# Cross-attention contexts on four quarters of the array, and other banks for the out products

### Which function is being tuned?

```python
kv_r = rope(kv_c)                                        # (b, 64, 64)
q_r = einsum('bshq,hqr->bhsr', rope(hidden_q @ Wq.T @ w_kc_q), W_qr)
scores = einsum('bhsr,bhlr->bhsl', q_r, einsum('bld,hdr->bhlr', kv_r, W_kr))
attn = softmax(scores)
ctx_c = einsum('bhsl,bld->bhsd', attn, kv_r)             # the contexts
ctx = einsum('bhsd,hkd->bhsk', ctx_c, w_kc_kv)           # (b, s, 16*128)
x = x + ctx @ Wo.T                                       # the last two are folded into one weight, wop
```

### Which lines change?

The contexts of batches 3 to 7 become four products of 256 columns each: each row half of the array multiplies the left 256 columns into its own output half (bank 7) and the right 256 columns into the other half (bank 1), and VectorE copies them out in two copies. Those of batches 0 to 2 become two parts in bank 7, each two products of 256 columns; the first part (0,) is issued ahead of the transposes and scores of its step, the second (1,) after them. The out products use banks 0, 4, 0, 0 (blocks 0 to 2) and 0, 4, 5, 3 (block 3) and their waits follow. The folded weight's halves are laid out to match. The expert stage's first products wait for the last context copy in place of an out sum.

```diff
--- before.py
+++ after.py
@@ -318,8 +318,8 @@
             sem("keysT_ps"), sem("keysT"), sem("fold_ps"), sem("fold_high"), sem("fold_low"))
         s_oTp, s_oT, s_wpp, s_wp, s_wkp, s_wk = (
             sem("outsT_ps"), sem("outsT"), sem("out_fold_ps"), sem("out_fold"), sem("key_fold_ps"), sem("key_fold"))
-        c_kvc, c_kvt, c_kvr, c_kvTp, c_kvT, c_rm0 = (
-            sem("kv_c"), sem("kvt"), sem("kvr"), sem("kvT_ps"), sem("kvT"), sem("rope_first"))
+        c_kvc, c_kvt, c_kvr, c_kvTp, c_kvT, c_rm0, c_ctx0 = (
+            sem("kv_c"), sem("kvt"), sem("kvr"), sem("kvT_ps"), sem("kvT"), sem("rope_first"), sem("context_part"))
         c_proj, c_rm, c_ropeG, c_ropeV, c_lat, c_qb = (
             sem("c_proj"), sem("c_rm"), sem("c_ropeG"), sem("c_ropeV"), sem("c_lat"), sem("c_qb"))
         c_sum, c_inv, c_exn, c_ctxv, c_cn, c_co, c_xc = (
@@ -379,7 +379,8 @@
         yr_pair = [y[:, :, :].rearrange("p t (h f two) -> p (t h) f two", f=8, two=2) for y in yr]
         yr_head = [y[:, :, :].rearrange("p t (h d) -> p (t h) d", d=HD) for y in yr]
         rope_tiles = lambda blk: range(AHEAD if blk else 0, 12)
-        out_bank = lambda blk, t: bank[(0, 1, 4, 5 if blk == 3 else 0)[t]]
+        out_bank = lambda blk, t: bank[(0, 4, 5, 3)[t] if blk == 3 else (0, 4, 0, 0)[t]]
+        context_banks = lambda b: (bank[7], bank[1] if b > 2 else bank[7])
         OUT_AT = {6: 0, 8: 1, 10: 2}
         pos_bank = lambda b: bank[1] if b < 3 else bank[7]
         LAT_AT = [{4: 0, 7: 1, 11: 2}] + [{6: 0, 8: 1, 11: 2}] * 3
@@ -645,8 +646,8 @@
                 w.wait_ge(s_wp, g)
                 for q in range(2):
                     for h2 in range(2):
-                        h = 2 * q + h2
-                        last = mm(e, bank[4][64 * h2:64 * h2 + 64, q * D:(q + 1) * D], wkv_s[:, 4 * g + h, :], woT[:, g % 2, h, :], True, True)
+                        h, at = 2 * q + h2, 64 * (h2 ^ (g > 1))
+                        last = mm(e, bank[4][at:at + 64, q * D:(q + 1) * D], wkv_s[:, 4 * g + h, :], woT[:, g % 2, h, :], True, True)
                 last.then_inc(s_wpp, 1)
 
             def first_norm_T(c):
@@ -749,15 +750,23 @@
                 w.wait_ge(s_xtl, 10 + 2 * min(blk + 1, 3))
                 transposes(e, [(bank[6][:, q * P:(q + 1) * P], ex[b % 4][:, q * P:(q + 1) * P]) for q in range(4)]).then_inc(s_exT, 1)
 
-            def contexts(blk, b):
+            def contexts(blk, b, parts=(0, 1)):
+
                 i = 8 * blk + b
                 w.wait_ge(s_exs, 32 + i + 1)
                 w.wait_ge(c_cn, i)
                 w.wait_ge(r_route, RK * (blk - 1) + 5 if blk else 0)
-                for odd in range(2):
-                    rows = slice(64 * odd, 64 * odd + 64)
-                    last = mm(e, bank[7][rows, :], kvr[rows, b, :], ssb[b % 2][rows, :], True, True)
-                last.then_inc(c_ctxv, 1)
+                if b > 2:
+                    w.wait_ge(c_rm, 12 * (blk + 1) + AHEAD if blk < 3 else 48)
+                    w.wait_ge(r_route, RK * blk)
+                if parts == (1,):
+                    w.wait_ge(c_ctx0, 3 * blk + b + 1)
+                for part in parts:
+                    for odd in range(2):
+                        rows, at = slice(64 * odd, 64 * odd + 64), 64 * (odd ^ part)
+                        last = mm(e, context_banks(b)[part][at:at + 64, 256 * part:256 * part + 256], kvr[rows, b, :],
+                                  ssb[b % 2][rows, 256 * part:256 * part + 256], True, True)
+                last.then_inc(c_ctxv if 1 in parts else c_ctx0, 1)
 
             def norm_T(blk, k):
                 w.wait_ge(s_xhat, 9 + blk + 1)
@@ -768,14 +777,13 @@
 
             def cross_out(blk, t, part):
                 w.wait_ge(c_cn, 8 * blk + 2 * t + 2)
-                w.wait_ge(s_ex, 32 + 8 * blk + 7 if t == 2 else 32)
-                w.wait_ge(r_route, RK * blk if t else 0)
-                if blk < 3:
-                    w.wait_ge(c_rm, 12 * (blk + 1) + AHEAD)
-                    w.wait_ge(c_xc, 4 * blk + 1 if t == 3 else 0)
-                else:
-                    w.wait_ge(c_rm, 48)
-                    w.wait_ge(s_ex, 64 if t == 3 else 32)
+                w.wait_ge(c_rm, 12 * (blk + 1) + AHEAD if blk < 3 else 48)
+                if t == 1 or (blk == 3 and t == 2):
+                    w.wait_ge(s_ex, 32 + 8 * blk + 7)
+                elif blk == 3 and t == 3:
+                    w.wait_ge(s_ex, 64)
+                elif t > 1:
+                    w.wait_ge(c_xc, 4 * blk + (1, 3)[t - 2])
                 for n in range(4 * NP // 8 * part, 4 * NP // 8 * (part + 1)):
                     last = mm(e, out_bank(blk, t)[:, 0:D], qc[:, n, t * P:(t + 1) * P], wop[:, n, :], n == 0, n == NP - 1)
                 if part:
@@ -836,11 +844,15 @@
                 if blk < 3:
                     half_products(blk + 1, 0)
                 for s in range(12):
+                    if 4 <= s < 7:
+                        contexts(blk, s - 4, (0,))
                     if 3 <= s < 11:
                         cross_weights_T(blk, s - 3)
                     if s < 8:
                         cross_scores(blk, s)
-                    if s >= 4:
+                    if 4 <= s < 7:
+                        contexts(blk, s - 4, (1,))
+                    elif s >= 7:
                         contexts(blk, s - 4)
                     if s == (5, 1)[blk == 3] and blk:
                         route_step(blk - 1, 12)
@@ -858,7 +870,7 @@
             def gate_up(i, at):
                 w.wait_ge(t_xl, i + 1)
                 w.wait_ge(t_gu, i - 1)
-                w.wait_ge(c_xc, min(14 + i, 15))
+                w.wait_ge(c_cn, 32)
                 w.wait_ge(w_lo, E)
                 for k in range(KD):
                     cols = bass.ds(at + 2 * F * k, 2 * F)
@@ -1361,7 +1373,13 @@
             def context_out(blk, b):
                 i = 8 * blk + b
                 w.wait_ge(c_ctxv, i + 1)
-                e.tensor_copy(qc[:, :, b * 64:(b + 1) * 64], bank[7][:, :].rearrange("p (n s) -> p n s", s=S)).then_inc(c_cn, 1)
+                if b > 2:
+                    for part in range(2):
+                        last = e.tensor_copy(qc[:, 4 * part:4 * part + 4, b * 64:(b + 1) * 64],
+                                             context_banks(b)[part][:, 256 * part:256 * part + 256].rearrange("p (n s) -> p n s", s=S))
+                    last.then_inc(c_cn, 1)
+                else:
+                    e.tensor_copy(qc[:, :, b * 64:(b + 1) * 64], bank[7][:, :].rearrange("p (n s) -> p n s", s=S)).then_inc(c_cn, 1)
 
             def norm_T(blk, k):
                 w.wait_ge(s_xth, 10 + 2 * blk + k + 1)
```

### What does the profiler show before the change?

How to read it: one execution, slowest core, us unless ns; L and a number is a source line. 1 busy time by engine, 2 the same in 40 slices (tenths; PEclk the granted TensorE clock), 3 DMA queues, 4 the chain that set the end, 5 groups by cost and what they waited for, 6 DMA issues and landing times.

```text
span 731.0 us, 14957 instructions
## 1 busy us (share of the span) xinstructions
PE 654.5 (90%) x5522; PEld 477.2 (65%) x5522; DVE 526.2 (72%) x1223; ACT 331.0 (45%) x991; POOL 242.6 (33%) x219
## 2 busy tenths in 40 slices
PE   3786999998899999899989999999979899998770
PEld 2565777777787757567566676666646688887660
DVE  4998889996566879649895598946877846543562
ACT  1476789997660025401343013521267455543430
POOL 1112000000008436434176442772536000303454
PEclk9998899996999999999999999999989999999895
DMA  8799900000000000000001200011081233534454
GB/s 295 165 377 420 417 11 2 2 1 2 1 17 15 1 1 1 2 14 1 2 1 44 73 1 2 1 59 44 5 264 52 66 95 93 154 109 122 135 154 145
DMA packets 49894, 61.52 MB, mean 84 GB/s; under 512 B 15520, under 2 KB 42400, under 8 KB 49568
## 3 DMA queue, kind: packets, MB, share of 16 engines
q1 hardware_dynamic: 45088, 50.88, 20.9%
q0 software_dynamic: 3072, 8.39, 3.7%
q10 hardware_dynamic: 1664, 1.31, 0.6%
HBM read 29.37 MB, written 31.20 MB: 83 GB/s over the span
## 4 chain that ended last, share of the span: by engine, by line
PE 69%; DVE 15%; ACT 7%; issue 5%; DMA 2%; another core or an unknown queue 1%; POOL 1%; ACTq 0%; POOLq 0%; DVEq 0%
PE bank L355 59%; PE bank L364 10%; DVE m L1104 6%; DVE qmax L1347 2%; DVE csum L1356 2%; ACT kbd L1508 2%; DMA lncol<-in_L_attn_ln_kv_b 1%; ACT vbd L1494 1%; DVE wlo L1377 1%; POOL gb L1825 1%; ACT ex L1518 1%; DVE qc L1364 1%; ACT xth L1474 0%; ACT ex L1630 0%
## 5 line engine op out<-in xcount | busy, mean ns | idle before, releaser
L1104 DVE TENSOR_TENSOR m<-bank,cst 128x512 f32<-128x512 f32 x192 | 120.4, 681 | 32.5 <-PE bank L355 31.3
L1775 POOL TENSOR_TENSOR r<-m,m 128x512 f32<-128x512 f32 x80 | 104.4, 1328 | 118.5 <-DVE m L1104 95.2
L1630 ACT ACTIVATE ex<-bank,nmax 128x64 f32<-128x64 f32 x256 | 55.8, 333 | 59.0 <-DVE nmax L1350 59.0
L355 PE MATMUL bank<-xth,wbh 128*128 128x512 f32 x192 | 79.9, 416 | 2.8 <-DVE m L1104 2.8
L355 PE MATMUL bank<-xtl,wbh 128*128 128x512 f32 x192 | 75.2, 392 | 0.0
L355 PE MATMUL bank<-xth,wbl 128*128 128x512 f32 x192 | 75.2, 392 | 0.0
L1617 ACT ACTIVATE qc<-bank 128x512 f32<-128x512 f32 x32 | 17.4, 595 | 104.7 <-PE bank L355 104.7
L355 PEld LDWEIGHTS bank<-wop,qc 128*128 128x128 f32 x256 | 47.2, 192 | 25.9 <-issue 20.2
L355 PE MATMUL bank<-wop,qc 128*128 128x256 f32 x256 | 63.2, 393 | 0.0
L355 PE MATMUL bank<-r,wqk 64*64 64x512 f32 x512 | 57.7, 594 | 0.0
L1518 ACT ACTIVATE ex<-bank,nmax 128x64 f32<-128x64 f32 x256 | 54.2, 356 | 2.8 <-DVE nmax L1006 2.7
(11 more groups left out here) (217 smaller groups left out, 1499.4 us busy)
## 6 DMA issues: line engine op xcount, KB each, us to landing
slots<-cst SPq DMA_DIRECT2D x1, 13312.0 KB, 44.1
xs<-slots SPq DMA_DIRECT2D x46, 128.0 KB
slots<-ys SPq DMA_DIRECT2D x46, 128.0 KB
slots<-cst SPq DMA_DIRECT2D x1, 5120.0 KB, 50.4
wo_s<-in_L_xattn_Wo SPq DMA_DIRECT2D x1, 2048.0 KB, 17.8
wq_s<-in_L_xattn_Wq SPq DMA_DIRECT2D x1, 2048.0 KB, 11.5
wraw<-in_L_ffn_Wg SPq DMA_DIRECT2D x8, 256.0 KB, 4.9
wraw<-in_L_ffn_Wu SPq DMA_DIRECT2D x8, 256.0 KB, 5.1
```

What stands on the lines that cost most here:

```text
L355: return e.matmul(o, l, r, start=start, stop=stop, skip_group_check=True)
L1104: last = e.tensor_tensor(m4[n % 2][m][:, :].rearrange("p (b s) -> p b s", s=S), products[half][:, :].rearrange("p (b s) -> p b s", s=S), t ...
L1630: last = e.activation(ex[b % 4][:, (2 * n + odd) * 64:(2 * n + odd + 1) * 64], score_banks(b)[odd][:, n * 64:(n + 1) * 64], ACT.Exp, bias= ...
L1775: last = e.tensor_tensor(rope[n % 6][half][:, :], m4[n % 2][first][:, :], m4[n % 2][second][:, :], op)
```

### How fast was the old version?

| what | value |
|---|---|
| median of 3 runs | 724.44 us (723.49 to 727.57) |
| profiled execution | 732.79 us, span 731.0 us |
| TensorE matmul (PE) busy | 654.5 us, 90% |
| VectorE (DVE) busy | 526.2 us, 72% |
| ScalarE (ACT) busy | 331.0 us, 45% |
| GpSimd (POOL) busy | 242.6 us, 33% |
| chain that ended last | PE 69%, DVE 15%, ACT 7%, issue 5% |
| contexts (ssb,kvr, 64x512 outputs) | 128 MATMUL, median 592 ns |
| context copies (DVE, L1364) | 32, median 682 ns |

### What did the forecast say?

TensorE was taken to bound steps 7 to 11 of each attention stage, and VectorE's weight split the end of block 3. The terms -6.4 + 3.1 + 1.0 = -2.3 us gave 722.1 us, range 718.4 to 726.2.

### Did it help?

The edit cost 0.57% of the run time.

The changed kernel took 732.18 us (median of 42 executions, 727.75 to 735.84), the kernel before 728.62 us in the same comparison (42 executions). The ratio is 1.0057, with a 95% interval of 1.0037 to 1.0076: slower by some 4.1 us (0.0057 x 728.6), where 2.3 us less was forecast. Every ratio here is formed from the executions of both kernels without the few slow ones, such as one of 1574 us, so it is not quite the quotient of the two medians (1.0049).

What follows compares the result with a forecast made beforehand.

Steps and rivals of the forecast that it cites:

- the gain of a step: Steps 7 to 11 of each attention stage: a context as four quarter-array products takes about 0.43 us less of TensorE.
- the order: Batches 0 to 2, blocks 0 to 2: transposes and scores come after the wait for VectorE's copy, 1.0 us lost per block.
- I take 1.0 us lost there: Block 3: later scores push VectorE's queue by some 1.5 us, split copies add a little; 1.0 us lost in all.
- a shift of VectorE's queue of 1.5 us: Block 3: later scores, over two steps without query products to fill them, push VectorE's queue by some 1.5 us.
- the sentence on the other side: Steps 5 and 6, every block: stalls grow to 2.5 us each, clock falls, 727.5 us; slower by over 0.5% had chance 0.13.
- 6.4 us gained in blocks 0 to 2: Blocks 0 to 2: shorter contexts in five batches gain 2.15 us a block, 6.4 us in all.
- the other banks meet no new wait that lasts: Out products of the attention stages: moving them to other banks brings no lasting new wait, so no time was charged.

### Why was the prediction wrong?

- **The main cause.** The change issues the first half of a context, in batches 0 to 2, ahead of the transposes and scores of its step, and that half waits for VectorE's copy of the context before, so that the scores, which VectorE needs for its next maximum, come later too. TensorE idles, and its clock may fall behind the idle time. With both halves put behind the scores and all else of the change kept, the kernel took 722.34 us against 726.27 us before (ratio 0.9944); with them early it was 1.0057. So the early half costs 0.0113, some 8 us, and the rest of the change gains 0.0056, some 4 us.
- **Right: the gain of a step.** Four quarter-array products were put at 0.43 us less than two half-width ones. A context took 0.59 us of TensorE and not 1.01, 0.42 us less. (The forecast does not work out its 0.43; one round of 512 columns saved is 0.46 us by its own rows.) The Trainium skill, page "TensorEngine Tiling (Array Packing)", section "Gotcha 1: PSUM Pressure", says that different row tiles can't use one PSUM bank at the same time, by which a context would have been serial before, and its gain larger. The kernel before differs: its two row halves wrote to bank 7 in different partitions, and four instructions of 512 columns took 1.01 us, while the latents (the query products q_r), which work on all four quarters, took 3.66 us for 32, 0.46 us a round of four. One after another, four rounds would be 1.8 us. The measurement decides: they ran two at a time, and the gain is that of going from two rounds of 512 columns to two of 256.
- **Right for the order, without its clock: blocks 0 to 2.** The order was put at 1.0 us a block, 3.1 us for the three (the product is 3.0). Where the clock held it cost 0.93, 1.00 and 0.90 us over the kernel with both halves behind the scores, and 1.32 and 1.27 us in blocks 0 and 2 when it was put alone on the kernel before. With the early halves in blocks 0 to 2 alone the ratio was 0.9982 against 0.9944 without them, 2.8 us, but with overlapping intervals. In profiles in which the clock fell behind the wait, the three blocks were 4.8 us (clock fallen in two of them) and 6.15 us (in all three, the changed kernel) longer. So the term was right for what it counted, and left out the clock.
- **Wrong: "I take 1.0 us lost there", for block 3.** With the early halves in block 3 alone the ratio was 1.0028 against 0.9944 without, 6.1 us. The prediction reckoned a shift of VectorE's queue of 1.5 us, partly made good at the end. The shift alone was larger: in the changed kernel's profile, in which the clock held over both waits, block 3 took 71.55 us, and 68.64 us with both halves behind the scores, 2.9 us. There is no query product in block 3 to fill the waits, so TensorE idled 2.1 us in step 5 and 1.7 to 2.2 us in step 6. From the scores of step 4 to those of step 7 it took 12.25 us at full clock and 15.99 us where the clock fell (0.65 on average), against 10.55 us before, at 0.85. Little was made good at the end, as the last weight is split behind the same copies in VectorE's queue: it was done at 570.09 us, 0.3 us ahead of the expert stage's first product.
- **Wrong: the clock was left to the sentence on the other side.** No term of the sum has it. That sentence named the delayed loop and the fallen clock, 727.5 us, which is 3.1 us above the kernel before as it then stood (724.44 us); measured were some 4.1 us (732.18 us beside 728.62 us). Its condition, 2.5 us in steps 5 and 6 of every block, was met nowhere in full: step 5's wait was 0.20 to 0.23 us in blocks 0 to 2 and 2.07 us in block 3, so that its price came near is in part luck. In block 0 the granted clock was 0.52 for 3.5 us after 2 us of idle time. In block 3 of the kernel with early halves there alone it was 0.51 from 541 to 551 us, from behind the first of the two waits on; with transposes of a constant added to keep TensorE busy, it was 0.98 and block 3 took 72.15 us in place of 74.33 us. The Trainium skill, page "TensorE: Matmul & The Clock Gate", section "What's actually happening", says that the slow clock is the default state and that activity releases it; the trace agrees, as added work made the stage shorter.
- **Too large: 6.4 us gained in blocks 0 to 2.** The kernel without the early halves gained 0.0056, 4.1 us (1.8 to 6.4 us by its interval). Its profile shows 1.81 us in block 0 and 0.93 us in block 2, where 2.1 us each was forecast; block 1's 2.86 us contains a half-clock stretch of the kernel before. Two parts in one bank took 1.25 to 1.30 us in place of 1.01 us there, in three steps of each of these blocks. And "the other banks meet no new wait that lasts" missed 0.38 us in blocks 1 and 2: bank 1 still holds the routing's positions when the first four-quarter context wants it.
- **What stays open.** Filling the idle time of blocks 0 to 2 kept the clock up there (260.11 us for the three in place of 263.43 us) and yet did not make the kernel faster (ratio 1.0072), as block 3 took 74.72 us in place of 71.55 us. Whether the one brings about the other or they fell together by chance was not settled. The profiled execution of the changed kernel (727.12 us) was shorter than all its timed ones (727.75 us and more), so its 71.55 us may be the exception. So the clock's part of the loss in blocks 0 to 2 has no timed number, and neither has its part in block 3: there the ratios with and without the added work (0.9970 and 1.0028) have overlapping intervals, and only the profiles tell them apart. The measured terms, -4.1 us for the rest of the change, 2.8 us for the early halves in blocks 0 to 2 and 6.1 us in block 3, add up to 4.8 us, beside the 4.1 us of the comparison.

### What carries over to other kernels?

A product that must wait for a bank should not stand ahead of work that need not wait, least of all of the scores that feed the loop which frees the bank; splitting it and issuing a half early gains nothing if the half needs the same bank. Price an idle time of about 2 us on TensorE not at its length alone but with the half-clock stretch that may follow it. A stage without filler work is the one in which a longer loop shows: cost each block by itself, and not one block times four.

### What did the runs show of the hardware?

- The same waits did not always bring the clock down. Step 6's 2.3 and 1.6 us were followed by half clock in blocks 0 to 2 in the changed kernel's profile, and in none of them in that of the kernel before with the early half alone (granted clock 1.00 over 25 us around each). In block 3 it was the other way: over waits of 2.07 and 2.18 us the clock stayed at 1.00 in the changed kernel's profile, and it fell to 0.51 over 10 us behind 2.08 us with early halves in block 3 alone. A kernel's profile can thus miss a cost that its timed executions have.
- Parts of the program that no kernel here changed differ as much as the whole effect: block 0's context transposes began at 235.14 to 242.65 us of the span in the eight profiles. The granted clock up to there differs with it: 0.96 in the two that came there first (235.14 and 235.42 us), 0.94 in the three at 239.93 to 241.39 us, 0.92 in the three at 242.20 to 242.65 us. The first and the last of them:

```profile
0.00:235.14 235.14, 202.17 (x2022) 154.62 (x2022) 190.34 (x464) 154.85 (x456) 39.79 (x37) 0.96 0.39 134
0.00:242.65 242.65, 210.39 (x2023) 159.90 (x2023) 190.68 (x464) 154.75 (x456) 39.78 (x37) 0.92 0.37 130
```

  So such a difference between two profiles is no effect of a change further on. Stage lengths from a common event on were good to some hundredths of a microsecond where the clock held (84.31, 84.33 and 84.35 us for the same block 0).
- Two parts in one bank, with a wait of TensorE for itself between them, took 0.3 us more than one product pair of the same columns (1.30 us and not 1.01). Whether the wait or the other output halves of the second part cost it was not tested.
